# Third pair of maxima scores one step later, zero fills ahead of the convolution, four lower weight parts by GpSimd

### Which function is being tuned?

```python
x = x + tanh(g_xattn[0]) * xattn0(layernorm(x), k, bias, ctx, ctx, 8)      # long convolution
x = x + tanh(g_ffn[0])   * ffn0(layernorm(x), ...)                          # 8 experts, top 2, and a shared one
x = x + tanh(g_xattn[1]) * xattn1(layernorm(x), mask, ctx, ...)             # 32 heads of 8
x = x + tanh(g_ffn[1])   * ffn1(layernorm(x), ...)                          # 64 experts, top 6, and a shared one

# xattn0
kv = v[:, :, :, None, :] * x2[:, :, None, :, :]
y = irfft(rfft(kv) * k_f)[..., :L] + kv * skip
out = einsum('bhijl,bhil->bhjl', y, x1)

# xattn1
w = softmax(max(q @ k.T * inv_sqrt_d + mask, lowest))
a = tanh(gate) * softmax(q @ a_k.T * inv_sqrt_d)
out = (w @ v + a @ a_v) @ Wo
```

### What does the change do?

- `PAIR_STEPS`: the third pair of maxima scores (m = 2) goes from step 4 to step 5, and the fourth, fifth and sixth from 5, 6 and 7 to 6, 7 and 8; the seventh and eighth stay at 9 and 10. VectorE's lower part of the output, the residual and the lower part of x each follow one pair earlier in its order.
- The fills of attention's tiles go from behind GpSimd's first FFN to the front of its program: two tiles first of all, five behind the mixer's rstd.
- The lower parts of weight chunks 11 to 14 are made by GpSimd behind the convolution, and the first down projection waits for them.
- GpSimd's product with the skip sum goes from behind the last group to ahead of group 10.
- Each weight chunk is loaded once the upper part of two chunks before is made, no longer its lower part.
- The identity has a semaphore of its own, so that PE's first transposes don't wait for the other constants.
- The first FFN's first normalization is done between the mixer's residual additions.

```diff
--- before.py
+++ after.py
@@ -203,11 +203,12 @@
 
 
         in_x = [sem("in_x0"), sem("in_x1")]
-        in_ctx, in_const, in_late = sem("in_ctx"), sem("in_const"), sem("in_late")
+        in_ctx, in_const, in_late, in_ident = sem("in_ctx"), sem("in_const"), sem("in_late"), sem("in_ident")
         in_toep = [sem("in_toep0"), sem("in_toep1")]
         in_raw = [sem("in_raw0"), sem("in_raw1")]
 
-        chunk_hi, chunk_lo, later_lo = sem("chunk_hi"), sem("chunk_lo"), sem("later_lo")
+        chunk_hi, chunk_lo, down_lo, later_lo = sem("chunk_hi"), sem("chunk_lo"), sem("down_lo"), sem("later_lo")
+        DOWN_CHUNKS = range(11, 15)
         consts = sem("consts")
         passed = sem("passed")
         gates_ready = sem("gates_ready")
@@ -233,7 +234,7 @@
         def mixer_sync(sp):
             sp.dma_start(X[:, 0:4, :], x[0:4].rearrange("b s c -> s b c")).then_inc(in_x[0], 16)
             sp.dma_start(X[:, 4:8, :], x[4:8].rearrange("b s c -> s b c")).then_inc(in_x[1], 16)
-            sp.dma_start(ident[:], ident_d).then_inc(in_const, 16)
+            sp.dma_start(ident[:], ident_d).then_inc(in_ident, 16)
             sp.dma_start(CTXT[:], ctx_t.rearrange("p (k b s) -> p k b s", k=KC, b=NSEQ)).then_inc(in_ctx, 16)
             sp.dma_start(bias_b[:], bias.partition_broadcast(P)).then_inc(in_const, 16)
             sp.dma_start(G[:], gates.partition_broadcast(P)).then_inc(in_const, 16)
@@ -246,13 +247,14 @@
 
                     sp.wait_ge(a_y, h + 1)
                     sp.dma_start(T[:, par, :], toep[h]).then_inc(in_toep[par], 16)
-                    sp.wait_ge(chunk_lo, h + 1)
+                    if h > 1:
+                        sp.wait_ge(chunk_hi, h - 1)
                     sp.dma_start(w_raw[:, bass.ds(h * WCHUNK, WCHUNK)], w_ffn0[h]).then_inc(in_raw[par], 16)
             sp.wait_ge(a_res, 4)
             sp.dma_start(wa_raw[:], w_attn.rearrange("p (k n) -> p k n", k=KC)).then_inc(in_late, 16)
 
         def mixer_scalar(act):
-            act.wait_ge(in_const, 16 * 6)
+            act.wait_ge(in_const, 16 * 5)
             act.activation(TG[:], G[:], ACT.Tanh).then_inc(gates_ready, 1)
             act.activation(THG[:], HG[:], ACT.Tanh).then_inc(gates_ready, 1)
             for n in range(4):
@@ -269,12 +271,19 @@
                 pool.wait_ge(a_var, half + 1)
                 four = slice(4 * half, 4 * half + 4)
                 pool.tensor_tensor(rstd[:, four], veps[:, four], mhalf[:, four], ALU.pow).then_inc(a_rstd, 1)
+            attn.constants_gpsimd(pool, range(2, 7))
             pool.wait_ge(a_vt, 4)
             pool.wait_ge(in_ctx, 16)
             for i in range(0, GROUPS // 2):
                 for par in range(2):
                     h = 2 * i + par
 
+                    if h == 10:
+                        pool.wait_ge(a_skip, 1)
+                        pool.tensor_tensor(
+                            U[:].rearrange("p k b (h j) -> p (k b h) j", j=GI),
+                            CTXT[:].rearrange("p k b (h j) -> p (k b h) j", j=GI),
+                            SK[:].unsqueeze(2).to_broadcast([P, KC * NSEQ * GROUPS, GI]), ALU.mult).then_inc(a_u, 1)
                     pool.wait_ge(a_y, h + 1)
                     grid = "p m (b j i) -> p (m b) j i"
                     v = VT[:, :, :, bass.ds(h * GI, GI)].rearrange("p m b i -> p (m b) i")
@@ -283,16 +292,15 @@
                         KV[:, par].rearrange(grid, b=NSEQ, i=GI),
                         v.unsqueeze(2).to_broadcast([P, KC * NSEQ, GI, GI]),
                         k.unsqueeze(3).to_broadcast([P, KC * NSEQ, GI, GI]), ALU.mult).then_inc(a_kv, 1)
-            pool.wait_ge(a_skip, 1)
-            pool.tensor_tensor(
-                U[:].rearrange("p k b (h j) -> p (k b h) j", j=GI),
-                CTXT[:].rearrange("p k b (h j) -> p (k b h) j", j=GI),
-                SK[:].unsqueeze(2).to_broadcast([P, KC * NSEQ * GROUPS, GI]), ALU.mult).then_inc(a_u, 1)
+            for n, h in enumerate(DOWN_CHUNKS):
+                split_lo(pool, h + 1, bass.ds(h * WCHUNK, WCHUNK), down_lo)
+                if n == 1:
+                    ffn0.norm.gpsimd(pool, FIRST)
 
         def mixer_tensor(pe):
             pe.sem_inc(a_y, 2)
             pe.sem_inc(a_zread, 2)
-            pe.wait_ge(in_const, 16 * 6)
+            pe.wait_ge(in_ident, 16)
             for n in range(4):
                 pe.wait_ge(a_xn, 2 * n + 2)
                 for kb in range(KC):
@@ -320,7 +328,6 @@
 
         def mixer_vector(dve):
             st = Steps(dve, a_steps, 0)
-            dve.sem_inc(chunk_lo, 2)
             dve.memset(mhalf[:], -0.5).then_inc(consts, 1)
             dve.memset(ones_bf[:], 1.0).then_inc(consts, 1)
             for half in range(2):
@@ -339,7 +346,8 @@
                     dve.wait_ge(a_rstd, b // 4 + 1)
                 dve.tensor_scalar(XN[:, b, :], X[:, b, :], mv[:, b, 0:1], rstd[:, b:b + 1],
                                   ALU.subtract, ALU.mult).then_inc(a_xn, 1)
-            dve.wait_ge(in_const, 16 * 6)
+            dve.wait_ge(in_ident, 16)
+            dve.wait_ge(in_const, 16 * 5)
             dve.tensor_copy(ident_r[:], ident[:]).then_inc(consts, 1)
             dve.tensor_copy(before[:], before_f[:]).then_inc(consts, 1)
 
@@ -367,7 +375,8 @@
                         ps[:, 4 + 2 * par:6 + 2 * par, :].rearrange(grid, b=NSEQ, i=GI),
                         x1.unsqueeze(2).to_broadcast([P, KC * NSEQ, GI, GI]), ALU.mult).then_inc(a_zread, 1)
 
-                    split_lo(dve, h + 1, bass.ds(h * WCHUNK, WCHUNK), chunk_lo)
+                    if h not in DOWN_CHUNKS:
+                        split_lo(dve, h + 1, bass.ds(h * WCHUNK, WCHUNK), chunk_lo)
                     dve.wait_ge(a_zread, 2 + h + 1)
                     dve.tensor_reduce(R[:, :, :, bass.ds(h * GI, GI)].rearrange("p l b j -> p (l b) j"),
                                       Z[:, par].rearrange(grid, b=NSEQ, i=GI), AX_X, ALU.add).then_inc(a_red, 1)
@@ -381,6 +390,14 @@
                 dve.wait_ge(a_rt, n + 1)
                 xs = X[:, 2 * n:2 * n + 2, :].rearrange("p b c -> p (b c)")
                 dve.scalar_tensor_tensor(xs, ps[:, n, :], TG[:, 0:1], xs, ALU.mult, ALU.add).then_inc(a_res, 1)
+                if n == 0:
+                    dve.wait_ge(a_res, 1)
+                    ffn0.norm.stats(dve, FIRST)
+                if n == 1:
+                    ffn0.norm.aggregate(dve, FIRST)
+                    ffn0.norm.variance(dve, FIRST)
+                if n == 2:
+                    ffn0.norm.scale(dve, FIRST)
 
 
         class Norm:
@@ -661,6 +678,8 @@
                 pe.wait_ge(self.hl, NTG * (b + 1) + g + 1)
                 if g == 0:
                     pe.wait_ge(self.res, 1 + b)
+                    if self.layer == 0 and b is FIRST:
+                        pe.wait_ge(down_lo, len(DOWN_CHUNKS))
                 k0, nk = TGROUPS[g]
                 for k in range(k0, k0 + nk):
                     w = P if k < KT - 1 else KLAST
@@ -683,7 +702,7 @@
                 for s in (self.ht, self.down, self.res, self.weighted):
                     pe.sem_inc(s, 1)
                 if self.layer == 0:
-                    pe.wait_ge(chunk_lo, 2 + GROUPS)
+                    pe.wait_ge(chunk_lo, GROUPS - len(DOWN_CHUNKS))
                 else:
                     pe.wait_ge(later_lo, 1 + GROUPS)
                 self.x_tensor(pe, FIRST)
@@ -738,7 +757,8 @@
                 if self.layer == 1:
                     dve.memset(earlier[:], 0.0).then_inc(self.pread, 1)
                 dve.wait_ge(consts, 6 if self.layer == 0 else 8)
-                self.norm.vector(dve, 0, lambda: None)
+                if self.layer == 1:
+                    self.norm.vector(dve, FIRST, lambda: None)
                 self.x_vector(dve, 0)
                 self.r_vector(dve, 0)
 
@@ -765,7 +785,8 @@
                 body(NSEQ - 1, True)
 
             def gpsimd(self, pool, beside=None):
-                self.norm.gpsimd(pool, 0)
+                if self.layer == 1:
+                    self.norm.gpsimd(pool, FIRST)
                 if beside:
                     beside(pool)
 
@@ -798,7 +819,7 @@
 
             FX, FQK, FV, FA, FQT0, FQT1, FKT0, FAT0, FKT1, FAT1 = range(10)
 
-            PAIR_STEPS = (0, 2, 4, 5, 6, 7, 9, 10)
+            PAIR_STEPS = (0, 2, 5, 6, 7, 8, 9, 10)
 
             def pair_beside(self, step):
                 return [self.PAIR_STEPS.index(step)] if step in self.PAIR_STEPS else []
@@ -950,16 +971,19 @@
                 pool.wait_ge(chunk_hi, GROUPS + 1)
                 pool.tensor_tensor(wa_lo[:], wa_raw[:], wa_hi[:].bitcast(F32), ALU.subtract).then_inc(later_lo, 1)
 
-            def constants_gpsimd(self, pool):
-
-                for tile, value in ((QS[:], 0.0), (AS[:], 0.0), (KS[:], 0.0), (QB[:].bitcast(F32), 0.0), (VOUT[:], 0.0),
-                                    (VINN[:], 0.0), (ONES[:], 0.0)):
+            def constants_gpsimd(self, pool, which):
+
```

(23 more changed lines are left out.)

### Where does the old version spend its time?

How to read it: one execution, slowest core, us unless ns; L and a number is a source line. 1 busy time by engine, 2 the same in 40 slices (tenths; PEclk the granted TensorE clock), 3 DMA queues, 4 the chain that set the end, 5 groups by cost and what they waited for, 6 DMA issues and landing times.

```text
span 821.4 us, 14078 instructions
## 1 busy us (share of the span) xinstructions
PE 734.4 (89%) x5640; PEld 577.2 (70%) x5640; DVE 415.9 (51%) x927; ACT 320.5 (39%) x671; POOL 186.1 (23%) x234
## 2 busy tenths in 40 slices
PE   2795799999979677989899999999898699999998
PEld 2232699999979455667676676666655588888887
DVE  5999555555564243554425345253532455455453
ACT  2122344444424404362616262534444244444442
POOL 3464200000040410231303130312101122222222
PEclk9999599999989957997969696978999699999999
DMA  4353100000000000211111111010111000000000
GB/s 166 88 181 104 51 2 1 1 1 1 1 1 1 21 3 14 58 41 31 41 31 41 31 23 48 12 50 13 53 24 42 1 7 8 7 7 8 1 7 14
DMA packets 20832, 25.37 MB, mean 31 GB/s; under 512 B 2720, under 2 KB 16416, under 8 KB 20512
## 3 DMA queue, kind: packets, MB, share of 16 engines
q1 hardware_dynamic: 20768, 24.47, 10.4%
HBM read 19.75 MB, written 1.05 MB: 25 GB/s over the span
## 4 chain that ended last, share of the span: by engine, by line
PE 76%; DVE 19%; ACT 1%; DMA 1%; issue 1%; SPq 1%; POOL 0%; DVEq 0%; ACTq 0%; PEldq 0%
PE ps L83 16%; PE ps L84 14%; PE ps L85 14%; PE ps L1077 8%; PE ps L1034 5%; PE ps L1061 4%; PE ps L638 4%; PE ps L1063 4%; PE ps L1040 3%; DVE xn_then_rope L1353 3%; DVE row_max L1331 3%; DVE w_lo L230 3%; PE ps L1014 2%; DVE z L365 2%; DVE mixed_t L372 2%
## 5 line engine op out<-in xcount | busy, mean ns | idle before, releaser
L1331 DVE TENSOR_REDUCE row_max<-ps 128x4 f32<-128x512 f32 x128 | 82.1, 684 | 153.8 <-PE ps L1040 153.8
L83 PE MATMUL ps<-w_hi,xt_hi 128*128 128x352 f32 (+4 forms) x368 | 134.1, 364 | 7.6 <-DVE hidden L608 5.7
L1258 ACT ACTIVATE probs<-ps 128x512 f32<-128x512 f32 x128 | 77.0, 603 | 149.0 <-PE ps L1077 87.0
L84 PE MATMUL ps<-w_lo,xt_hi 128*128 128x352 f32 (+4 forms) x368 | 128.3, 349 | 0.0
L85 PE MATMUL ps<-w_hi,xt_lo 128*128 128x352 f32 (+4 forms) x368 | 128.1, 348 | 0.0
L597 ACT ACTIVATE silu_gate<-ps 128x176 f32<-128x176 f32 (+1 forms) x168 | 56.7, 338 | 149.3 <-PE ps L85 149.0
L83 PEld LDWEIGHTS ps<-w_hi,xt_hi 128*128 128x128 f32 x368 | 71.8, 195 | 15.1 <-DVE hidden L608 6.0
L83 PE MATMUL ps<-w_hi,hidden_t_hi 128*128 128x256 f32 (+1 forms) x272 | 82.2, 302 | 0.0
L84 PE MATMUL ps<-w_lo,hidden_t_hi 128*128 128x256 f32 (+1 forms) x272 | 76.5, 281 | 0.0
L85 PE MATMUL ps<-w_hi,hidden_t_lo 128*128 128x256 f32 (+1 forms) x272 | 76.4, 281 | 0.0
L85 PEld LDWEIGHTS ps<-w_hi,xt_lo 128*128 128x128 f32 x368 | 71.9, 195 | 6.0
(11 more groups left out here) (176 smaller groups left out, 1407.2 us busy)
## 6 DMA issues: line engine op xcount, KB each, us to landing
w_raw<-in_w_ffn SPq DMA_DIRECT2D x32, 404.0 KB, 3.2
q_blocks<-q_t SPq DMA_DIRECT2D x64, 48.0 KB
toeplitz<-in_toep SPq DMA_DIRECT2D x16, 128.0 KB, 3.1
residual<-in_x SPq DMA_DIRECT2D x2, 512.0 KB, 4.6
ctx_t<-in_ctx_t SPq DMA_DIRECT2D x1, 1024.0 KB, 6.9
wa_raw<-in_w_attn SPq DMA_DIRECT2D x1, 1024.0 KB, 4.7
q_blocks<-max_t SPq DMA_DIRECT2D x64, 8.0 KB
out<-residual SPq DMA_DIRECT2D x8, 128.0 KB, 1.7
```

The source lines that it names most:

```text
L83: pe.matmul(out, hi, w_hi, start=first, stop=False)
L84: pe.matmul(out, hi, w_lo, start=False, stop=False)
L1258: act.activation(PR[:, k % 4, :, :].rearrange("p t q -> p (t q)"), ps[:, 2 + k % 2, :], ACT.Exp).then_inc(self.skread, 1)
L1331: dve.tensor_reduce(MX[:, r, part, :, at:at + 2].rearrange("p w j -> p j w"), ps[:, k % 2, :].rearrange("p (j w s) -> p j w s", j=2, w=2), ...
```

### What were the times without the change?

| | before |
|---|---|
| median of 3 runs | 823.61 us (812.08 to 829.22) |
| the profiled execution | 823.16 us |
| its span in the trace | 821.4 us |
| mean granted TensorE clock | 0.909 |
| PE busy | 734.4 us, 89% |
| VectorE (DVE) busy | 415.9 us, 51% |
| ScalarE (ACT) busy | 320.5 us, 39% |
| GpSimd (POOL) busy | 186.1 us, 23% |
| chain that ended last | PE 76%, DVE 19% |
| mixer, about | 0 to 88 us |
| first FFN, about | 88 to 270 us |
| attention, about | 270 to 605 us |

### Faster or slower?

The kernel now needs 4.3% less time.

The changed kernel takes 782.49 us (median of 4 runs, 782.33 to 783.62) against 826.41 us for the kernel before in the same comparison (4 runs, 812.08 to 829.31). The ratio is 0.957, 95% interval 0.946 to 0.969: faster. It comes from the runs of each kernel within 1.5% of its fastest, so it understates the distance of the medians, 0.947, because the kernel before scatters over 17 us and the new one over 1.3 us.

What follows compares the result with a forecast made beforehand. PE was taken to bound attention, through its stop and the half clock behind it, and VectorE the mixer. Terms 6 + 27 + 8 + 6 = 47 us (stop, clock, first FFN, mixer) took 824 to 777 us, range 762 to 805 us.

Steps and rivals of the forecast that it cites:

- The clock gives back some 27 of the 37 us that it cost: Attention: a shorter stop keeps the clock up in most bodies, giving back some 27 of 37 us.
- About 1 us per body from the shorter stop, 6 us in all: Attention: about half of PE's 1.96 us stop goes, 1 us in each of six bodies.
- the stop would partly turn into a wait for the lower part of the output: Attention: only about half the stop goes, since PE then waits for the lower part of the output instead.
- The moved fills give the first FFN 8 us: First FFN: zero fills moved to the front no longer hold VectorE's xn_f for 7.27 us; 8 us gained.
- The mixer gains 6 us net: Mixer: VectorE's shorter chain, less PE's own pace, the skip product's delay and the fills; 6 us net gain.
- the removal of four lower parts from VectorE: Mixer: three lower parts at 0.9 us and one stretched to 4.44 us leave VectorE's chain.
- The norm between the residuals, counted at 2 us: End of the mixer: the norm overlaps the residual, about 2 us.
- The fills in front, feared at up to 4 us: Mixer: fills at the front can hold the first normalizations for some 4 us, counted against the gain.
- The lower parts on GpSimd cost nothing: Mixer: four lower parts on GpSimd are needed only by the first down projection, so they cost nothing.

### Why was the prediction right, and where a term of it was wrong?

The main cause of the 41 us is TensorE's clock in attention. In the kernel before PE stood once per body for 1.96 us, and behind five of these six stops its granted clock fell from full, 2.4 GHz, to half, 1.2 GHz, for 10 to 17 us. In the changed kernel no stop in these six bodies is longer than 0.83 us, and in all bodies the clock stays at 2.4 GHz. That the clock is the cause, and not the waiting, is shown from both sides. With the stop of the old kernel filled by eight unneeded matmuls, the order unchanged, it took 794.7 us instead of 824.1, and attention 340.3 us instead of 367.95: 27.7 us for nothing but a busy PE. A body is then 38.8 us long, the same as bodies of the old order, with their stop of 1.96 us open, whose clock happened to stay up (38.84 us). With one useless VectorE operation added to the changed kernel, which made the stop 3.25 us long, it took 823.9 us instead of 782.5, of which the six longer stops explain 14.5 us and the half clock that came back behind each of them the rest. With the order alone changed the kernel took 786.5 us, so neither the moved fills nor the mixer has a part in it.

Point by point:

- **The clock gives back some 27 of the 37 us that it cost.** The step was right, that a shorter stop keeps the clock up; that 27 us came out so exactly, 27.7 us with the stop filled, was in part luck. The prediction took the cost as length times missing clock over four stretches, 5.3 + 8.6 + 6.8 + 16.6 = 37 us, and expected the clock to stay up in most bodies. It stayed up in all six, but the whole cost was smaller than 37 us. In the kernel before, the five bodies with a fall are 42.29, 45.26, 43.37, 45.24 and 44.96 us long, together 26.9 us more than five of 38.84 us. Of the difference some 4.5 us are two short stops, 0.26 and 0.63 us, that a body has at full clock and not at half; the rest was not traced. The two errors cancelled. Half a stop proved short enough: with 0.84 us of it left in the old place the clock never fell in the bodies either. The clock's cost also differs between executions: 27.7 us is that of the profiled one of 823 us, with a mean clock of 0.909, while the kernel's quickest runs, 809 to 812 us, had 0.924 to 0.932. The Trainium skill, "TensorE: Matmul & The Clock Gate", section "HAM oscillation — how this bites in real kernels", describes a loop of this kind: a wait in each turn, a clock that drops in it, and the next piece of work done at the lower clock; by that page the answer is to avoid idle gaps, and the runs here agree, with 794.7 us instead of 824.1 once the gap was filled. The waits in its example are longer than the 1.96 us that were enough here.
- **About 1 us per body from the shorter stop, 6 us in all.** Somewhat small: the order alone, with the clock at full on both sides, is worth 8.0 us, since a body is 37.4 us long against 38.8 us with the stop filled. The forecast that the stop would partly turn into a wait for the lower part of the output was right, 0.82 us of it, and this takes in the 0.26 us that the old order waits there at full clock. The wait of 0.64 us at the transposes of x behind VectorE's residual is no part of the change: the old order has it too (0.63 us) whenever the clock is up.
- **The moved fills give the first FFN 8 us.** Right: 7.8 us. With the fills moved alone the FFN was 8.6 us shorter. A normalization of 0.41 us on VectorE had stood for 7.27 us while GpSimd wrote zeros, PE had then been idle for 5.72 us, and the clock fell behind that too. The place of the fills isn't all of it: with the fills still behind the FFN but the largest tile first (together with the mixer's parts of the change), the normalization stood for 4.39 us, PE for 2.84 us, the clock stayed up, and the FFN was 4.4 us shorter. The Trainium skill, "SBUF — State Buffer", section "SBUF: two separate sides", says that VectorE and GpSimd share a pair of ports under an exclusive lock, held for the whole instruction. The durations here agree that VectorE is shut out altogether: a lower part of 0.98 us that began while GpSimd was in a product of 1.95 us took 2.56 us. In the FFN VectorE was held for longer than any one fill takes (3.52 us at most), through several of them back to back.
- **The mixer gains 6 us net.** Wrong: it lost 2.0 us. The mis-sized term is the removal of four lower parts from VectorE, counted as three of 0.9 us and one of 4.44 us, 7.1 us together. They went, but the convolution became 1.9 us longer instead of 7.1 us shorter (from VectorE's first product to the first sum with the skip part 69.5 us against 67.6), as VectorE's remaining twelve took 21.8 us where sixteen had taken 22.2 us. I treated 0.9 us as the price of the operation, while it is its price when GpSimd isn't in a two-input product: before, the lower part mostly began as the product ended, and in the changed kernel the two often overlap. Which part of the change moved them onto each other (the loads, the skip product or the chain) was not tried; that it isn't chance is argued from the traces, 21.8 to 23.0 us for twelve in three of the new mixer, 21.0 to 22.2 us for sixteen in four of the old one, but 29.9 us in a fifth. The norm between the residuals, counted at 2 us, brought 0.2 us: from the first sum with the skip part to the FFN's first transpose it was 7.6 us before and 7.3 us after, because the normalization, now behind GpSimd's lower parts, took 1.5 us longer. The fills in front, feared at up to 4 us, stretched the eight first normalizations from 2.8 to 5.9 us and cost some 2.5 us: VectorE's first product begins at 15.4 us with them and at 12.9 us in the same mixer without them. That it began at 15.1 us in the kernel before hides this cost; without the fills the new mixer starts it 2.2 us sooner, a gain that the sum left out: PE's first transpose, which no longer waits for all constants but only for the identity, begins at 9.1 us instead of 11.3. With the mixer's parts alone, the fills not in front, the mixer ended 0.9 us earlier, within the spread of executions.
- **The lower parts on GpSimd cost nothing.** Wrong for the same reason: no wait of PE for them is seen, but VectorE's normalization took 1.97 us behind one of them instead of 0.41.

The sum was 47 us and 41 came: 27.7 + 8.0 for attention, 7.8 for the FFN, less 2.0 for the mixer and 0.5 for the rest. The gain that was missing is the mixer's, 8 us, and attention made up 2.7 us of it.

### What carries over to other kernels?

Where a loop is bound by TensorE, look for the single longest stop of each turn and for the granted clock just behind it. If the clock falls there, the stop can cost more in clock than in waiting: here 3.5 to 6.4 us for each 1.96 us. Splitting the stop, or putting a few matmuls into it, is then worth more than shortening the waits' sum. And a sum by length times missing clock overstates the cost; a body whose clock stayed up, if a trace has one, gives the price directly. Before operations go to GpSimd to free VectorE, ask which operations of VectorE from on-chip memory (SBUF) to on-chip memory will overlap them: work that PE doesn't wait for can still hold up the engine that PE waits for.

### What did the runs show of the hardware?

- A stop of 1.96 us, in a PE otherwise nearly always busy, was followed by half clock in five of six bodies of the kernel before, in five of six with the fills alone moved and in four of six with the mixer's parts alone; in the others, as at 588 us in the kernel before, the clock stayed at 1.00 behind the same 1.96 us. Stops of 0.84 us (with 0.24 and 0.64 us near it) and of 0.82 and 0.64 us brought no fall in the bodies of two profiled executions, one fall in a third; stops of 3.25 us did in six of six.
- The length of a stop doesn't decide alone. In the first FFN a stop of 2.84 us, in the kernel with the mixer's parts alone changed, was followed by no fall, and one of 5.72 us, in the kernel before, was. What makes the FFN differ from attention was not tested.
- The clock is a large part of what makes the time uncertain from run to run: the kernel before spread over 809 to 830 us, with a mean clock of 0.924 to 0.932 in its runs up to 812 us and 0.897 to 0.899 in those above 827.5 us, the changed one over 782.3 to 783.6 us. It isn't all of it: one run of 827.2 us had 0.926.
- Matmuls that compute nothing needed keep the clock up as well as a body without a fall has it: with eight of 512 columns in the stop, 2.13 us, a body took 38.8 us, and with four, 1.20 us, the kernel was as fast (794.3 us).
- The mixer can fall into different rhythms with the same code. In the profiled execution with the filled stop, whose mixer is that of the kernel before, VectorE's sixteen lower parts took 29.9 us instead of 22.2, and the first FFN began 8.3 us later (98.57 us). In two other executions of the same mixer they took 21.0 and 21.7 us.
